# Attention bound taken for eight heads at a time, a third slot in the weight stream, row scales stored row by row

### Which function is being tuned?

```python
x = x + attention(layernorm(x))     # causal softmax(q k^T / 8) v, then the O projection
h = bit_linear(layernorm(x), w1)    # rows quantised to 8 bits, weights to -1, 0, 1
h = silu(depthwise_conv1d(h, conv_w, conv_b))    # 3 taps along the sequence
x = x + bit_linear(h, w2)

def act_quant(x):
    scale = 127.0 / jnp.clip(jnp.max(jnp.abs(x), axis=-1, keepdims=True), 1e-05)
    return jnp.clip(jnp.round(x * scale), -128, 127) / scale
def weight_quant(w):
    scale = 1.0 / jnp.clip(jnp.mean(jnp.abs(w)), 1e-05)
    return jnp.clip(jnp.round(w * scale), -1, 1) / scale
```

### What was edited?

`K`, `Q`, squares, sums, root, spread and the copy of the bound go in two halves of a tile, heads 0 to 7 and heads 8 to 15, and the exponentials of a half need only its own bound; `urgency` takes K, Q and V in halves too. The weight stream has three load slots in place of two, while the ternary stores keep two; their space comes from one slot less for queries and one less for turned heads. The scales of the quantised rows, before stored with one transfer per sequence from ScalarE's queue, are stored by SyncE after each block of 128 rows. All this passes through `plan_front`, so the order of all engines in the front is made anew.

```diff
@@ -20,8 +20,9 @@
 HID = 4096
 EPS = 1e-5
 XR_SLOTS = 2
-Q_SLOTS = 10
-TT_SLOTS = 11
+Q_SLOTS = 9
+TT_SLOTS = 10
+WS_SLOTS = 3
 LAG = 3
 
 
...
@@ -85,8 +86,7 @@
             when(n >= 2 and n % 2 == 0, ("xqsp", n // 2 - 1)))
         if n % 2:
             add(("xqsp", n // 2), "sp", 0.512, 0, ("xqo", n))
-        if n % (4 * NP) == 4 * NP - 1:
-            add(("g1", n // (4 * NP)), "act", 0.4, (9, n), ("xqo", n))
+        add(("g1", n), "sp", 0.1, 0, ("xq", n))
     for t in range(NTL):
         p = t % NP
         before = t // NP * NP - 1
...
@@ -111,18 +111,20 @@
             add(("turn", n), "job", 0, 0, ("norm", n),
                 when(n >= TT_SLOTS, ("O", 8 * ((n - TT_SLOTS) // 8) + 7)))
             add(("tt", n), "dve", 0.4, (1, n), ("turn", n))
-            for w, kind in enumerate("KQ"):
-                m = 16 * t + 8 * w + r
-                add(("sq", m), "dve", 0.42, (2, m), (kind + "o", n), when(m >= 4, ("N", m // 4 - 1)),
-                    when(m, ("sq", m - 1)))
         for g in range(4):
             n = 4 * t + g
+            for c in range(4):
+                m = 4 * n + c
+                add(("sq", m), "dve", 0.42, (2, m), ("KQ"[g % 2] + "o", 8 * t + 4 * (g // 2) + c),
+                    when(m >= 4, ("N", m // 4 - 1)), when(m, ("sq", m - 1)))
             add(("N", n), "job", 0, 0, *[("sq", 4 * n + c) for c in range(4)])
-            add(("No", n), "dve", 0.66 if g < 3 else 1.35, (1, n), ("N", n))
-        add(("root", t), "pool", 0.65, (0, t), ("No", 4 * t + 3))
-        add(("bdiag", t), "dve", 0.25, (0, t), ("root", t))
-        add(("B", t), "job", 0, 0, ("bdiag", t))
-        add(("cbias", t), "dve", 0.2, (0, t), ("B", t))
+            add(("No", n), "dve", 1.35 if g % 2 else 0.66, (1, n), ("N", n))
+        for half in range(2):
+            i = 2 * t + half
+            add(("root", i), "pool", 0.65, (0, i), ("No", 4 * t + 2 * half + 1))
+            add(("bdiag", i), "dve", 0.25, (0, i), ("root", i), when(i, ("B", i - 1)))
+            add(("B", i), "job", 0, 0, ("bdiag", i))
+            add(("cbias", i), "dve", 0.2, (0, i), ("B", i))
     for half in range(2):
         add(("OB", half), "job", 0, 0, ("weights", 15))
         add(("OBout", half), "dve", 0.66, (1, half), ("OB", half))
...
@@ -130,8 +132,8 @@
     add(("Wout", 0), "dve", 0.4, (1, 0), ("W", 0))
     for w in range(2 * WU):
         kind = "wsum" if w < WU else "tern"
-        back = ("wsum", w - 2) if w < WU + 2 else ("tern", w - WU - 2)
-        add(("wl", w), "sp", 0.256, 0, ("OBout", 1) if w < 2 else back)
+        back = ("wsum", w - WS_SLOTS) if w < WU + WS_SLOTS else ("tern", w - WU - WS_SLOTS)
+        add(("wl", w), "sp", 0.256, 0, ("OBout", 1) if w < WS_SLOTS else back)
         if w < WU:
             add(("wsum", w), "dve", 0.66, (8, w), ("wl", w))
         else:
...
@@ -153,7 +155,7 @@
         add(("logits", st), "pe", 0.22, 0,
             when(st >= 1, ("logits", st - 1)), when(st >= 2, ("exp", st - 2)),
             when(st >= 4, ("attend", st - 4)), when(kc == 0, ("Ko", n)), when(kc == 0, ("Qo", n)))
-        add(("exp", st), "act", (1.14, 0.93, 0.72, 0.5)[o], (1, st), ("logits", st), ("cbias", t))
+        add(("exp", st), "act", (1.14, 0.93, 0.72, 0.5)[o], (1, st), ("logits", st), ("cbias", 2 * t + hp // 4))
         if diag:
             add(("mask", st), "dve", 0.28, (0, st), ("exp", st))
         add(("attend", st), "pe", 0.088 * (4 - o) + 0.03, 0, when(st >= 1, ("attend", st - 1)), ("mask" if diag else "exp", st),
...
@@ -189,12 +191,12 @@
 
     def urgency(name):
         kind, n = name
-        t = n // dict(xT=4, K=8, Q=8, V=8, N=4, B=1, turn=8, O=8, xqT=4, OB=2, W=1)[kind]
-        late = dict(turn=-1.0, B=-0.9, W=-0.8, xT=0.0, N=0.05, K=0.1, Q=0.2, V=0.4, OB=0.9, xqT=0.3, O=0.45)[kind]
-        if kind in ("O", "xqT"):
-            t += 0.5
+        t, r = divmod(n, dict(xT=4, K=8, Q=8, V=8, N=4, B=2, turn=8, O=8, xqT=4, OB=2, W=1)[kind])
         if kind in ("turn", "B", "W"):
-            t = 0
+            return (dict(turn=-1.0, B=-0.9, W=-0.8)[kind], n)
+        late = dict(xT=0.0, N=0.05, K=0.1, Q=0.12, V=0.15, OB=0.9, xqT=0.8, O=0.95)[kind]
+        if kind in ("K", "Q", "V"):
+            late += 0.2 * (r // 4)
         return (t + late, n)
 
     def start(now, engine, name, cost):
...
@@ -574,14 +576,15 @@
                                    xr_loaded[i % XR_SLOTS], 16)
 
             def load_weight(w):
-                if w in (0, 1):
+                b = w % WS_SLOTS
+                if w < WS_SLOTS:
                     sync.wait_ge(ob_ready, 2)
-                elif w < WU + 2:
-                    sync.wait_ge(wsum_done, w - 1)
+                elif w < WU + WS_SLOTS:
+                    sync.wait_ge(wsum_done, w - WS_SLOTS + 1)
                 else:
-                    sync.wait_ge(tern_done, w - WU - 1)
-                sync.dma_start(out=wst[:, (w % 2) * 512:(w % 2 + 1) * 512],
-                               in_=w_unit(w % WU)).then_inc(ws_loaded[w % 2], 16)
+                    sync.wait_ge(tern_done, w - WU - WS_SLOTS + 1)
+                sync.dma_start(out=wst[:, b * 512:(b + 1) * 512],
+                               in_=w_unit(w % WU)).then_inc(ws_loaded[b], 16)
 
             def store_ternary(w):
                 sync.wait_ge(tern_done, w + 1)
@@ -599,6 +602,13 @@
                 sync.wait_ge(xqT_out, 2 * pair + 2)
                 sync.dma_start(out=t_xqs[s, :, :, v * 256:(v + 1) * 256],
                                in_=xqT.rearrange("p (c t) -> p c t", c=8)).then_inc(xq_spilled, 16)
+
+            def spill_g1(n):
+                s, u = divmod(n, NT)
+                sync.wait_ge(xq_ready, n + 1)
+                sync.dma_start(out=t_g1s[s, u * 128:(u + 1) * 128].rearrange("(p o) -> p o", o=1),
+                               in_=g1col[:, n:n + 1],
+                               allow_slow_non_contiguous=True).then_inc(g1_spilled[s], 16)
 
             def load_w1(g):
                 sync.wait_ge(k_ps, 8 * NTL)
...
@@ -798,14 +810,14 @@
                     if n == 0:
                         pe.wait_ge(const_loaded, 48)
                     pe.wait_ge(sq_ready, 4 * n + 4)
-                oc = 4 * (n % 2) + c
+                oc = 4 * (n % 4 // 2) + c
                 h = pe.matmul(bank_of(job)[0:8, :], ones8s[:, oc * 8:(oc + 1) * 8],
                               sq[:, c * 512:(c + 1) * 512], start=(c == 0), stop=(c == 3))
                 if c == 3:
                     h.then_inc(n_ps, 1)
 
-            def spread_bound(job, t):
-                pe.wait_ge(bnd_dg, t + 1)
+            def spread_bound(job, i):
+                pe.wait_ge(bnd_dg, i + 1)
                 pe.matmul(bank_of(job)[:, 0:8], ones_sq[0:8, :], dg8[:, :],
                           start=True, stop=True).then_inc(b_ps, 1)
 
...
@@ -1005,17 +1017,11 @@
                                bank_of(job).bitcast(F16).rearrange("p (c t) -> p c t", c=8),
                                AF.Copy, bias=-1536.0).then_inc(xqT_out, 1)
 
-            def spill_g1(s):
-                act.wait_ge(xq_ready, (s + 1) * NT)
-                act.dma_start(out=t_g1s[s, :].rearrange("(u p) -> p u", p=128),
-                              in_=g1col[:, s * NT:(s + 1) * NT],
-                              allow_slow_non_contiguous=True).then_inc(g1_spilled[s], 16)
-
             def exponent(st):
                 t, hp, kc = steps[st]
                 o = max(0, (kc - 4 * (t % NP)) * 128)
-                if hp == 0 and kc == 0:
-                    act.wait_ge(cb_ready, t + 1)
+                if hp % 4 == 0 and kc == 0:
+                    act.wait_ge(cb_ready, 2 * t + hp // 4 + 1)
                 act.wait_ge(log_ps, st + 1)
                 act.activation(
                     ptil[:, (st % 4) * 1024:(st % 4 + 1) * 1024].rearrange(
...
@@ -1203,8 +1208,9 @@
 
             def square(m):
                 t, r = divmod(m, 16)
-                w, oc = divmod(r, 8)
-                if w == 0:
+                g, c = divmod(r, 4)
+                oc = 4 * (g // 2) + c
+                if g % 2 == 0:
                     ve.wait_ge(k_out, 8 * t + oc + 1)
                     src = K_sb[:, oc * S + (t % NP) * 512:oc * S + (t % NP + 1) * 512]
                 else:
@@ -1218,24 +1224,31 @@
             def lengths_out(n, job):
                 t, g = divmod(n, 4)
                 p = t % NP
-                col = 2 * p + g if g < 2 else 6 + g
+                half, queries = divmod(g, 2)
+                col = 8 + half if queries else 4 * half + p
+                c = 10 + 4 * half
                 ve.wait_ge(n_ps, n + 1)
                 ve.reduce_max(nm[:, col:col + 1], bank_of(job)[0:8, :], axis=AX.X).then_inc(n_out, 1)
-                if g == 3:
+                if queries:
                     ve.drain()
-                    ve.reduce_max(nm[:, 10:11], nm[:, 0:2 * p + 2], axis=AX.X)
-                    ve.reduce_max(nm[:, 11:12], nm[:, 8:10], axis=AX.X)
```

(88 more changed lines are left out.)

### Where does the old version spend its time?

How to read it: one execution, slowest core, us unless ns; L and a number is a source line. 1 busy time by engine, 2 the same in 40 slices (tenths; PEclk the granted TensorE clock), 3 DMA queues, 4 the chain that set the end, 5 groups by cost and what they waited for, 6 DMA issues and landing times.

```text
span 2093.0 us, 44996 instructions; the slowest of 8 cores (2074.6 to 2093.0 us)
## 1 busy us (share of the span) xinstructions
PE 1937.0 (93%) x15042; PEld 1109.3 (53%) x15042; DVE 1558.1 (74%) x2814; ACT 1292.1 (62%) x1482; POOL 65.3 (3%) x168
## 2 busy tenths in 40 slices
PE   6889999999897999997778999999999999999998
PEld 2434444454443445444436666666666666666653
DVE  2586676685686878767568997988979797988971
ACT  2516768888651768878845765665657465665651
POOL 1110000000000100000000000000000000000000
PEclk9999999999999999999669999999999999999999
DMA  8534444444424343465536101001000101000001
GB/s 154 131 111 144 129 126 137 143 123 133 137 74 91 108 132 111 143 175 156 157 108 102 36 1 56 31 31 56 31 26 31 56 31 56 31 31 31 31 31 51
DMA packets 125695, 182.01 MB, mean 87 GB/s; under 512 B 15648, under 2 KB 64928, under 8 KB 125472
## 3 DMA queue, kind: packets, MB, share of 16 engines
q1 hardware_dynamic: 119040, 170.72, 27.1%
q0 software_dynamic: 2304, 8.39, 2.4%
q10 hardware_dynamic: 4128, 0.02, 0.1%
HBM read 145.52 MB, written 41.96 MB: 90 GB/s over the span
## 4 chain that ended last, share of the span: by engine, by line
PE 75%; DVE 7%; DMA 6%; issue 5%; ACT 3%; DVEq 2%; SPq 1%; POOL 0%; ACTq 0%; POOLq 0%
PE f_op L972 19%; PE f_hp L917 10%; PE f_hp L915 10%; PE a_fp L778 9%; PE a_lp L731 7%; PE a_av L753 6%; PE a_fp L790 4%; PE a_fp L833 4%; DMA w_s<-a_w 2%; ACT a_pt L1020 2%; DMA a_vw<-vw 2%; DMA a_xl<-x 1%; PE a_fp L802 1%; DMA a_xr<-x 1%; DVE a_w L1364 1%
## 5 line engine op out<-in xcount | busy, mean ns | idle before, releaser
L1020 ACT ACTIVATE a_pt<-a_lp,a_cb 128x1024 bf16<-128x1024 f32 (+3 forms) x640 | 607.6, 987 | 116.5 <-PE a_lp L731 106.3
L972 PE MATMUL f_op<-f_w2q,f_hq 128*128 128x512 fp8e4 x2048 | 481.2, 379 | 0.0
L915 PE MATMUL f_hp<-f_xq,f_w1q 128*128 128x257 bf16 x2048 | 476.1, 275 | 3.2 <-DVE f_sm L1464 0.9
L917 PE MATMUL f_hp<-f_xq,f_w1q 128*128 128x257 bf16 x2048 | 477.0, 276 | 0.0
L1069 ACT ACTIVATE f_tp<-f_h,f_cb,f_cw 128x512 f32<-128x512 f16 x256 | 207.3, 810 | 341.8 <-DVE f_h L1426 341.7
L972 PEld LDWEIGHTS f_op<-f_w2q,f_hq 128*128 128x128 f16 x2048 | 200.2, 98 | 194.4
L753 PEld LDWEIGHTS a_av<-a_v,a_pt 128*128 128x128 bf16 x4352 | 202.2, 100 | 160.5 <-issue 100.1
L753 PE MATMUL a_av<-a_v,a_pt 128*128 128x65 bf16 x4352 | 246.5, 198 | 33.1 <-DVE a_pt L1248 15.4
L1426 DVE TENSOR_TENSOR f_h<-f_hp,f_g 128x514 f16<-128x514 f32 x256 | 176.4, 689 | 121.8 <-PE f_hp L917 121.6
L731 PE MATMUL a_lp<-a_q,a_k 64*128 64x512 bf16 (+3 forms) x1280 | 239.4, 371 | 8.7 <-ACT a_pt L1020 7.0
L915 PEld LDWEIGHTS f_hp<-f_xq,f_w1q 128*128 128x128 fp8e4 x2048 | 202.2, 99 | 64.6 <-issue 11.6
(11 more groups left out here) (115 smaller groups left out, 1692.7 us busy)
## 6 DMA issues: line engine op xcount, KB each, us to landing
a_ws<-w SPq DMA_DIRECT2D x256, 256.0 KB, 3.0
a_xr<-x SPq DMA_DIRECT2D x64, 256.0 KB, 3.4
out<-f_ob SPq DMA_DIRECT2D x32, 512.0 KB, 2.8
a_xl<-x SPq DMA_DIRECT2D x30, 512.0 KB, 4.8
x_s<-a_x SPq DMA_DIRECT2D x32, 256.0 KB, 3.6
xq_s<-a_xt SPq DMA_DIRECT2D x16, 512.0 KB, 4.6
w_s<-a_w SPq DMA_DIRECT2D x128, 64.0 KB, 2.9
f_x<-x_s SPq DMA_DIRECT2D x32, 256.0 KB, 3.6
```

Of the source, the lines that this page charges most:

```text
L915: pe.matmul(hps[:, po:po + 257], wsl, xqt[:, xo + fc * 514:xo + fc * 514 + 257], start=(fc == 0), stop=(fc == 7))
L917: h = pe.matmul(hps[:, po + 512:po + 769], wsl, xqt[:, xo + fc * 514 + 257:xo + fc * 514 + 514], start=(fc == 0), stop=(fc == 7))
L972: h = pe.matmul(ops[:, bank * 512:(bank + 1) * 512], hq[:, hc * 512 + v * 128:hc * 512 + (v + 1) * 128], w2q[:, hc * 1024 + oh * 512:hc * ...
L1020: act.activation(ptil[:, (st % 4) * 1024:(st % 4 + 1) * 1024].rearrange("p (h q) -> p h q", h=2)[:, :, o:512], Lps[:, (st % 2) * 1024:(st ...
```

### How fast was the old version?

| | us |
|---|---|
| median of three runs | 2105.07 (2099.73 to 2108.58) |
| profiled execution, its own time | 2094.5 |
| its span, slowest core (all cores 2074.6 to 2093.0) | 2093.0 |
| TensorE busy | 1937.0 (93%) |
| VectorE busy | 1558.1 (74%) |
| ScalarE busy | 1292.1 (62%) |
| GpSimd busy | 65.3 (3%) |

### Did it help?

Slower: a run takes 9.9% more time than it did.

The changed kernel took 2319.52 us (median of all four runs; 2302.04 to 2449.87), the kernel before 2105.2 us: ratio 1.0994, 95% interval 1.0939 to 1.1049. It is 10% slower, where 2087 us were forecast.

A forecast was written before the change was run, and what follows sets the result against it. In the attention part, about the first 1,110 us, TensorE had the most work but did not set every stretch; no change was expected in the feed-forward part. 2105.07 - 8 - 8 - 4 + 2 = 2087 us, range 2062 to 2107 us.

The forecast's parts named there:

- stores of 512 B spread over the front should give back about 8 us: Front: row scales stored in 512 B pieces, not 8 KB, save 8 us, most of VectorE's 10.2 us residual-load wait.
- the earlier bound: Attention tiles: second-half projections run under first-half exponentials, saving 8 us, about 40% of TensorE's 20.8 us shortfall in 600:650 and 1000:1050.
- the third weight slot: Weight stream: removes much of VectorE's 32.0 us wait for weight loads; counted as 4 us, since VectorE idles elsewhere.
- the lost slots: Front: one slot fewer for queries and for turned heads costs perhaps 2 us.
- out of reach: Weight stream: the third slot cannot remove VectorE's 46.9 us wait for ternary stores, which still have two slots.
- The other side that I named: Front: bunched order puts VectorE before ternary stores while masks and evictions wait; 46.9 us doubles, ending at 2115 us.

### Why was the prediction wrong?

**The main cause.** The change stored the row scales after each block of 128 rows, one 4-byte value from each of 128 partitions, all side by side in 512 bytes of DRAM. Such stores hold up the other transfers, and 32 of them made the kernel 10% slower. Put alone into the kernel before they gave 2299.7 us, against 2306.9 us for the whole change and 2102.3 us for the kernel before; with the whole change kept but two stores for all scales the kernel took 2092.0 us. (2306.9 - 2092.0) / 30 is 7.2 us for each store more.

**Step that failed: "stores of 512 B spread over the front should give back about 8 us".** The prediction expected that one scale store for each row block, in place of one for each sequence, would remove most of a 10.2 us wait of VectorE, and gave the small stores no cost of their own. The sign was wrong: the term is +197 us with these stores alone and +215 us within the change, and VectorE's wait for residual loads, which it was to remove, grew from 10.2 to 25.5 us. The trace of before had the warning: one 8 KB store from ScalarE's queue took 18.1 us to land, a row load beside it 15.5 us, and VectorE waited 10.2 us. I took that for the price of a large burst, which cutting it up would lower. But its bytes don't explain 18 us: 256 KB residual loads landed in a median of 3.4 us in the same kernel. The pattern of its addresses is what the experiments found to cost, and the change makes a store of that pattern 32 times in place of twice. (How much of the 18.1 us is due to it was not tried: a store with its pieces 512 bytes apart landed in a median of 3.0 us, but once in 18.9.) The question that I didn't ask is what the 18.1 us are made of.

**What the property is.** It is the addresses in DRAM. With two stores for the real scales, stores of a constant at the same 32 places left the time at 2092.8 us with 512-byte pieces, at 2086.9 us with 4-byte pieces 512 bytes apart, and took it to 2352.4 us with the same 4-byte pieces side by side. Number, bytes, size of piece, source column and target tensor are thereby cleared. The Trainium skill, "DMA: Bandwidth & Descriptors", section "Specifications", says that below 512 B a transfer does a read-modify-write. The runs agree only in part: small pieces 512 bytes apart showed no cost, and those that share 512 bytes did. Why sharing costs stays open, as does the distance at which it stops. What can be seen is whose packets grow: with the 32 stores on ScalarE's queue, their own packets took 0.1% of the 16 engines' recorded time, while the packets of the transfers on SyncE's queue, the same in number and bytes as before, took 37.3% of the span in place of 27.1%. All eight cores make these stores at about the same time, so no run tells whether a core is held up by its own or also by its neighbours'.

**The queue gives no shelter.** With the same 32 stores from ScalarE's queue, the kernel took 2344.6 and 2346.8 us, although the loads and spills that wait are on SyncE's. The Trainium skill, same page, section "Issuing engines are not separate DMA queues", says that transfers of all issuing engines run on the same 16 DMA engines; the run agrees, as a second queue did not keep the first from slowing (27.1 to 37.3%).

**How a held-up transfer became lost time.** All engines run one planned order, and few buffers lie between them. After a store issued at 159.60 us VectorE waited 12.05 us for an earlier spill of quantised rows, TensorE 11.77 us for VectorE, and between 170 and 180 us TensorE was busy for 3.83 of 10 us at a granted clock of 0.50, its level of 1.2 GHz. With the small stores' pieces 512 bytes apart it was busy for 9.51 of these 10 us at full clock. Over the front VectorE's waits for ternary stores grew from 46.9 to 90.5 us and those for weight loads from 32.0 to 71.2 us. The mean granted clock of the slowest core fell from 0.972 to 0.934.

**The other terms.** For the earlier bound (-8 us), the third weight slot (-4 us) and the lost slots (+2 us) I counted -10 us in all. With the rest of the change and two stores the kernel was 10.3 us faster than before (2092.0 against 2102.3 us), so this sum held. That is in part luck, as its parts did not come where I put them. TensorE's busy time between 600 and 650 us stayed (38.17 before, 38.07 us then) and between 1000 and 1050 us too (41.01 and 40.09 us); it grew between 950 and 1000 us, from 36.47 us at a clock of 0.89 to 47.02 us at 0.98. VectorE's wait for ternary stores, which I called out of reach, fell from 46.9 to 22.1 us, and that for weight loads, which the slot was for, only from 32.0 to 24.0 us. Which part of the change gave how much was not tried.

**The other side that I named** was that a bunched order doubles the waits for ternary stores and ends at 2115 us. They did nearly double (46.9 to 90.5 us), but not by the order: with the same order and two stores they fell to 22.1 us. No rival in the prediction was a store that slows other transfers, so the range ended at 2107 us, some 200 us below the result.

### What carries over to other kernels?

Judge a small store by its address pattern and not by its bytes: one element from each of 128 partitions into one short contiguous stretch cost some 7 to 8 us in this kernel while it was streaming on all eight cores, and issuing it from ScalarE's queue rather than SyncE's did not help. When a trace shows a tiny transfer with a landing time many times that of large ones, find out what in it is slow before its number is multiplied. To spread such results row by row, give each element a line of its own in DRAM (512 bytes apart showed no cost here), or gather them and store seldom.

### What did the runs show of the hardware that was not expected?

- 128 pieces of 4 bytes, 512 bytes apart: no cost to be seen with 32 such stores. The same side by side: 2352.4 against 2086.9 us, 8.3 us for each.
- The time in packets grows in the other transfers: with 32 such stores from ScalarE's queue, SyncE's 119040 packets took 37.3% of the span in place of 27.1%, and the stores' own took 0.1%.
- A held-up transfer can be far from its usual time: a spill issued at 146.27 us was waited for until 174.84 us, while spills of quantised rows landed in a median of 4.6 us before. Scale stores were issued at 145.35 and 159.60 us; whether the later one slows a transfer that was issued ahead of it is not shown.
- The cost is not in proportion to the pieces: all kernels with real scales write 4096 of them, in 2, 8 or 32 stores, and took 2092.0, 2182.1 and 2306.9 us.
